# Queries from gated tokens with gate rows spread by DMA, and layer 0's routed scores and scaled routed values copied out of PSUM by ScalarE instead of VectorE

## Chip, core and metric

One core of one Trainium2 chip runs the whole program; nothing is shared with other cores. The metric is the device time of one execution in microseconds. The engines are TensorE (PE; PEld is its weight load), VectorE (DVE), ScalarE (ACT), GpSimd (POOL) and SyncE (SP, which only issues DMAs here).

## Reference

Two layers, each a token mixer and a routed feed-forward part, on 8 batches of 512 tokens of 128 features, in float32:

```
xn = layernorm(x)
x  = x + rwkv_scan(xn) + routed_attention(xn)        # layer 0: 16 heads of 8; 4 groups, 128 queries, 64 keys + a null key, 8 heads of 64
xn = layernorm(x)
x  = x + gated_state_scan(xn) + switch_head(xn)      # layer 1
# switch_head, 8 heads, 5 experts, DH 64, the 3 best of 5 by token and head:
ss_g, sd_g = sigmoid(x @ Ws) * top3, sigmoid(x @ Wd) * top3
q = einsum('bthed,bthe->bhtd', (x @ Wq), sd_g)       # 5 projections of a token, each times its gate, summed
k = einsum('bthed,bthe->bhtd', (x @ Wk), ss_g)
v = einsum('bthed,bthe->bhtd', (x @ Wv), ss_g)
attn = softmax(q * scale @ k^T);  out = attn @ v;  then Wo by expert, for the chosen experts
```

The gate is one number for a token, a head and an expert. It can be multiplied onto the projection (token by 512 outputs) or onto the token's 128 features ahead of the projection: the sum over experts is the same.

## The kernel before

The eight batches are a software pipeline. While layer 1 of batch i runs (`l1` stages), layer 0 of batch i+1 (`l0` stages) is put between its stages on each engine. Layer 1's order is `l1_slots()`: `emb`, then 60 chunks, then 32 heads-by-token-tile of attention (`att`), with `turn`, `z` and `fin` among them. Layer 0's place on each engine is the table `PLAN`: a slot number of layer 1 and the layer-0 stages that go there. Batch 0's layer 0 stands in `FIRST`, behind the preamble (p stages). Every engine runs its list strictly in order, with semaphores between engines.

A chunk (`l1_chunk`) is one matmul of a tile of 128 tokens with 512 columns of `wqkv_s`: one expert of keys, queries or values (4 tiles x 3 kinds x 5 experts = 60). It fills one of four PSUM banks (`YB`); DVE reads it, multiplies by the gates `sg` (L1704) and writes SBUF. For keys and values POOL adds the experts up (L765, `sum_add`). For queries DVE adds two of the experts (L1713) and PE transposes the three that are left (L1253) into one bank, where they add up; ACT copies that to `qT`. Keys are transposed once, after their sum (L1264). At most three gated tiles are in flight (`tr_part`, `q_add` and `sum_add` waits). The state scan of layer 1 (`l1_state`, L1663 to L1676) stands at DVE behind the fourth chunk.

Layer 0's pieces among the chunks are: `vr` and `kw` (four projections, L1074), `g` (L1088), `gq` and `gk` (transposes of gathered tokens, L1096, L1102), `small` (L1113 to L1117), then for each group `ax` (L1126) and `s` (L1133), whose bank DVE copies out in `se` (L1491). Later `vw` (L1177) is filled and DVE scales it into SBUF in `vwe` (L1535). `scan` (L1480) is two DVE scans of 512 steps for a pair of heads; it needs `kv` (L710, POOL), which needs `vb` from the DRAM scratch. SP issues those DMAs: `vre` writes `v` and `r` out (L622, L624), waits for both (`vr_sent`), and issues four loads of 512 KB (L617) that spread each row over 8 partitions; `kwe` loads the next `xTp` (L612) and `loadx` the next `xr` (L605).

## Time and profile before

| | us |
|---|---|
| median of 3 runs | 1521.68 (1521.11 to 1526.23) |
| the profiled execution | 1526.17 |
| its span, first to last instruction | 1524.3 |
| PE busy | 1390.7 (91%) |
| DVE busy | 1178.4 (77%) |
| POOL busy | 838.8 (55%) |
| ACT busy | 554.6 (36%) |

The profiled execution is 1.9 us longer than its span and 4.5 us above the median. Times within the trace count from the span's start. Busy times are sums of records; a line's share can be read against the span. A PE record of a matmul runs on into the next one, so that the distance of two starts, not the record's length, is what a matmul costs in a full stretch.

### The profile page before, as it was taken

What the parts mean: (1) busy time and instruction counts of PE and PEld (TensorE: products, weight loads), DVE (VectorE), ACT (ScalarE), POOL (GpSimd) and SP (SyncE); (2) the same over time, 40 slices, a digit from 0 to 9 for tenths busy, and PEclk for the clock granted to TensorE, in tenths of its full rate; (3) what the DMA queues carried; (4) which work ended last, traced back from release to release, by engine and by line L of the source; (5) the groups of instructions that cost most, each with busy time, mean ns of one, the idle gap of its engine ahead of it and who ended that gap; (6) DMA issues with size and microseconds to landing.
All of it is one profiled execution on the core that took longest, in us unless ns stands there. A gap on an engine that the chain in (4) does not pass through costs nothing.

```text
span 1524.3 us, 24129 instructions
## 1 busy us (share of the span) xinstructions
PE 1390.7 (91%) x8983; PEld 920.4 (60%) x8983; DVE 1178.4 (77%) x2064; ACT 554.6 (36%) x1230; POOL 838.8 (55%) x590
## 2 busy tenths in 40 slices
PE   4578899999999899999999899999999899998987
PEld 1377555774567555774567555774567555774465
DVE  6847777878877977878877977787878877878743
ACT  1221212642155312642165312642155312640164
POOL 0245276565656575566656575655656576543622
PEclk8689999999999999999999999999999999999999
DMA  9620020203020120203020120203020120200000
GB/s 307 189 66 11 24 61 0 57 12 90 1 56 2 44 58 1 56 12 90 1 56 2 45 57 1 57 12 90 0 57 1 39 63 1 57 1 8 0 2 8
DMA packets 35989, 64.45 MB, mean 42 GB/s; under 512 B 4305, under 2 KB 21922, under 8 KB 35234
## 3 DMA queue, kind: packets, MB, share of 16 engines
q1 hardware_dynamic: 31728, 51.13, 12.7%
q10 hardware_dynamic: 2610, 8.63, 1.6%
q0 software_dynamic: 1536, 3.15, 0.7%
q8 instruction: 73, 1.20, 0.3%
q14 instruction: 42, 0.34, 0.1%
HBM read 52.15 MB, written 10.75 MB: 41 GB/s over the span
## 4 chain that ended last, share of the span: by engine, by line
PE 71%; DVE 18%; issue 4%; ACT 4%; POOL 2%; ACTq 1%; DMA 0%; SPq 0%; DVEq 0%; POOLq 0%
PE bank L1239 23%; PE bank L1277 8%; PE bank L1285 8%; PE bank L1300 7%; DVE vb L1480 3%; PE bank L1126 3%; DVE yg L1746 3%; PE bank L1253 3%; PE bank L1074 2%; PE bank L1197 2%; PE bank L1144 2%; PE bank L1188 2%; PE bank L1177 1%; POOL lp L692 1%; DVE nmax L1724 1%
## 5 line engine op out<-in xcount | busy, mean ns | idle before, releaser
L1239 PE MATMUL bank<-wqkv_s,x2T 128*128 128x512 f32 x960 | 452.1, 600 | 9.4 <-DVE yg L1704 5.8
L1239 PEld LDWEIGHTS bank<-wqkv_s,x2T 128*128 128x128 f32 x960 | 170.4, 191 | 175.6 <-issue 139.0
L1704 DVE TENSOR_TENSOR yg<-bank,sg 128x512 f32<-128x512 f32 x336 | 221.3, 682 | 67.6 <-PE bank L1239 36.3
L1724 DVE TENSOR_REDUCE nmax<-bank 128x1 f32<-128x512 f32 x256 | 169.7, 679 | 103.9 <-PE bank L1277 103.9
L957 ACT ACTIVATE pr<-bank,nmax 128x512 f32<-128x512 f32 x256 | 175.9, 687 | 65.9 <-DVE nmax L1724 64.2
L848 ACT ACTIVATE pt<-bank 128x512 f32<-128x512 f32 x256 | 153.0, 598 | 112.2 <-PE bank L1285 110.2
L765 POOL TENSOR_TENSOR vv<-vv,yg 128x512 f32<-128x512 f32 x88 | 111.4, 1266 | 119.4 <-DVE yg L1704 112.4
L1285 PE MATMUL bank<-ident,pr 128*128 128x128 f32 x1024 | 165.8, 285 | 1.5 <-DVE yg L1746 1.5
L1277 PE MATMUL bank<-kT,qT 64*128 64x256 f32 x1024 | 146.1, 404 | 13.6 <-ACT pr L957 11.1
L1285 PEld LDWEIGHTS bank<-ident,pr 128*128 128x128 f32 x1024 | 109.0, 141 | 76.2 <-issue 57.3
L1300 PE MATMUL bank<-pt,vv 128*64 128x128 f32 x2048 | 140.2, 279 | 7.7 <-ACT pt L848 7.7
L765 POOL TENSOR_TENSOR oo<-oo,yg 128x512 f32<-128x512 f32 x88 | 119.7, 1360 | 42.2 <-DVE yg L1704 33.9
L779 POOL TENSOR_TENSOR yg<-yg 128x640 f32<-128x640 f32 x48 | 73.0, 1542 | 112.8 <-DVE yg L1746 112.8
L1300 PEld LDWEIGHTS bank<-pt,vv 128*64 128x64 f32 x2048 | 109.3, 136 | 30.5 <-issue 19.0
L692 POOL TENSOR_TENSOR lp<-lp,aa 128x512 f32<-128x512 f32 x40 | 53.3, 1348 | 125.9 <-ACT lp L857 125.9
L1277 PEld LDWEIGHTS bank<-kT,qT 64*128 64x128 f32 x1024 | 89.8, 187 | 49.8 <-ACT pr L957 18.9
L1746 DVE TENSOR_TENSOR yg<-bank,winr 128x1280 f32<-128x1280 f32 x64 | 92.4, 1486 | 32.9 <-issue 14.9
L1480 DVE TENSOR_TENSOR_SCAN vb<-dec,vb 128x512 f32<-128x512 f32 x64 | 114.6, 1831 | 0.8 <-POOL vb L710 0.8
L710 POOL TENSOR_TENSOR vb<-vb,kf 128x1024 f32<-128x1024 f32 x32 | 85.0, 2656 | 15.9 <-DMA vb<-v_scratch 15.9
L848 ACT ACTIVATE ax<-bank 128x512 f32<-128x512 f32 x64 | 38.3, 598 | 151.4 <-PE bank L1126 135.6
L848 ACT ACTIVATE kT<-bank 128x512 f32<-128x512 f32 x32 | 19.1, 596 | 197.2 <-PE bank L1264 197.2
L765 POOL TENSOR_TENSOR vv<-vv,pr 128x512 f32<-128x512 f32 x40 | 61.7, 1542 | 51.6 <-DVE pr L1704 48.0
(264 smaller groups left out, 2338.0 us busy)
## 6 DMA issues: line engine op xcount, KB each, us to landing
vb<-v_scratch SPq DMA_DIRECT2D x32, 512.0 KB, 5.9
rb<-r_scratch SPq DMA_DIRECT2D x32, 512.0 KB, 7.3
wqkv_s<-in_wqkv_dram ACTq DMA_DIRECT2D x1, 3840.0 KB, 13.3
xr<-in_x_dram SPq DMA_DIRECT2D x8, 256.0 KB, 10.2
v_scratch<-vb SPq DMA_DIRECT2D x8, 256.0 KB, 2.0
r_scratch<-rb SPq DMA_DIRECT2D x8, 256.0 KB, 2.0
xTp<-xT_scratch SPq DMA_DIRECT2D x8, 256.0 KB, 9.9
out_dram<-x SPq DMA_DIRECT2D x8, 256.0 KB, 2.3
```

Source lines behind the costliest of these rows:

```text
L710: gp.tensor_tensor(vb[:, q % 2, :, :], vb[:, q % 2, :, :], kf[:, :].unsqueeze(1).broadcast_to((P, 2, T)), ALU.mult).then_inc(kv_done, 1)
L765: gp.tensor_tensor(dst, dst, gated(c), ALU.add).then_inc(sum_add, 1)
L848: act.activation(dst, src, ACT.Copy, scale=scale).then_inc(banks.free_sem(unit), 1)
L957: act.activation(pr[:, a % 4, :], YB.bank(f"s{a}")[:, :], ACT.Exp, bias=nmax[:, a:a + 1], accum_out=den[:, a:a + 1]).then_inc(y_act, 1)
L1239: pe.matmul(bk[:, :], x2T[:, t * P:(t + 1) * P], wqkv_s[:, kind, e, :], start=True, stop=True)\
L1277: mm = pe.matmul(banks[hp][:, ks], qT[rows, c, t * P:(t + 1) * P], kT[rows, c, ks], start=True, stop=True)
L1285: mm = pe.transpose(bk[:, c * P:(c + 1) * P], pr[:, n % 4, c * P:(c + 1) * P], ident[:, :])
L1300: mm = pe.matmul(OBK[hp * DH:(hp + 1) * DH, h // 2 * P:(h // 2 + 1) * P], vv[:, c, k:k + DH], pt[:, (n - 1 + hp) % 4, c, :], start=(c == 0 ...
L1480: dve.tensor_tensor_scan(v1, dec[:, :], v1, 0.0, ALU.mult, ALU.add).then_inc(scan_done, 1)
L1704: dve.tensor_tensor(gated(c).rearrange("p (h d) -> p h d", h=H), YB.bank(f"y{c}")[:, :].rearrange("p (h d) -> p h d", h=H), g5[:, t, 1 if ...
L1724: dve.tensor_reduce(nmax[:, a:a + 1], YB.bank(f"s{a}")[:, :], X, ALU.max, negate=True)\
L1746: dve.tensor_tensor(yg[:, :].rearrange("p (h e d) -> p h e d", h=H, e=E)[:, h4], TB.bank(f"o{t}")[:, :].rearrange("p (h d) -> p h d", h=H) ...
```

## The change

Keys and values keep their 40 chunks. Queries are made another way, in 20 steps j (4 pairs of heads x 5 experts). The normalised tokens are transposed once into a PSUM bank (`x2`) and stay there; the gates `sg` are transposed (`gt`), copied by ACT, written to a DRAM scratch, and SP loads for each step the gate rows of two heads, spread over all 128 partitions (512 KB, L681 of the new kernel) into one of five slots. DVE multiplies both halves of a slot by the tokens in PSUM (128x1024, L1764), and PE multiplies two blocks of 64 weight columns with them (L1340) and adds up the five experts in the bank, already transposed. A slot is loaded again once its step's matmuls are done. The chunks' ring has three banks instead of four. The order of chunks is new, and `PLAN` and `FIRST` are new numbers for it. The `se` and `vwe` copies go from DVE to ACT.

```diff
-    return c // (KINDS * E), (KEY, QUERY, VALUE)[c // E % KINDS], c % E
+KV_ORDER = ((KEY, 0), (KEY, 1), (VALUE, 0), (KEY, 2), (VALUE, 1), (KEY, 3), (VALUE, 2), (VALUE, 3))
+Q_BLOCKS = ((12, 3), (15, 2), (18, 3), (21, 2), (25, 3), (28, 2), (32, 3), (35, 2))
...
+            def gates_in(j):                                              # SP
+                c, e = divmod(j, E)
+                two = gt_d[now[0]].rearrange("(c j e) t -> c e j t", j=2, e=E)[c, e]
+                sp.dma_start(slot_of(j).rearrange("p (j t) -> p j t", j=2), two.unsqueeze(0).broadcast_to((P, 2, T)))\
+                  .then_inc(gx_in[j % NSLOT], 16)
+            def l1_chunk(n):                                              # SP
+                if n == GT_AT:
+                    sp.wait_ge(*YB.was_read("gt"))
+                    sp.dma_start(gt_d[now[0]], gT).then_inc(gt_sent, 16)
+                    sp.wait_ge(gt_sent, at(gt_sent) + 16)
+                    for j in range(NSLOT):
...
+                        if j == NSLOT - 1:
+                            sp.wait_ge(st_ready, at(st_ready) + 1)
+                        gates_in(j)
+                if n < NCHUNK and chunk_kind(n)[1] == QUERY and step_of(n) + NSLOT < NSTEP:
+                    sp.wait_ge(*step_done(step_of(n)))
+                    gates_in(step_of(n) + NSLOT)
...
+                    for hp in range(2):                                   # PE
+                        h = 2 * c + hp
+                        mm = pe.matmul(bk[hp * DH:(hp + 1) * DH, :], wqkv_s[:, QUERY, e, h * DH:(h + 1) * DH],
+                                       slot_of(j)[:, hp * T:(hp + 1) * T], start=(e == 0), stop=(e == E - 1))
...
+                    dve.wait_ge(gx_in[j % NSLOT], at(gx_in[j % NSLOT]) + 16 * (j // NSLOT + 1))
+                    xg2 = slot_of(j).rearrange("p (j t) -> p j t", j=2)
+                    dve.tensor_tensor(xg2, YB.bank("x2")[:, :].unsqueeze(1).broadcast_to((P, 2, T)), xg2, ALU.mult)\
+                       .then_inc(qx_mul if j + 1 < NSTEP else x2_read, 1)
...
-                if kind == QUERY and e in TAKES:
-                    dve.tensor_tensor(gated(c), gated(c), gated(c - 1), ALU.add).then_inc(q_add, 1)
...
+            def l0_se(g):                                                 # ACT
+                copy(f"s{g}", RB, sel[:, g * H * NK:(g + 1) * H * NK], RB.bank(f"s{g}")[:, :])
+            def l0_vwe(g):                                                # ACT
+                act.wait_ge(sig_ready, at(sig_ready) + 1)
+                copy(f"vw{g}", RB, vw[:, g % 2, :, :].rearrange("p c d -> p (c d)"), RB.bank(f"vw{g}")[:, :], smt[:, n:n + 1])
...
-    "SP": ((0, "vre loadx kwe wsum.0 wsum.1"),),
+    "SP": ((5, "vre"), (22, "kwe"), (45, "loadx wsum.0 wsum.1")),
```

SP's list of a batch in the middle of the program was, before, two writes, four loads and the loads for the next batch (`v_scratch<-vb` and so on):

```order
51 L622 DMA v_scratch<-vb 128x512
52 L624 DMA r_scratch<-rb 128x512
53 L617 DMA vb<-v_scratch 128x1x1024
54 L617 DMA rb<-r_scratch 128x1x1024
55 L617 DMA vb<-v_scratch 128x1x1024
56 L617 DMA rb<-r_scratch 128x1x1024
57 L605 DMA xr<-in_x_dram 128x4x128
58 L612 DMA xTp<-xT_scratch 128x512
```

Now the same list of SP has the gates' write and five gate loads (`pt`, `yg` and `pr` are slots) ahead of it, and more of them behind:

```order
65 L687 DMA gt_scratch<-xn 40x512 [waits y_act]
66 L681 DMA pt<-gt_scratch 128x2x512 [waits pv_done,gt_sent]
67 L681 DMA pt<-gt_scratch 128x2x512
68 L681 DMA yg<-gt_scratch 128x2x512 [waits t_fill]
69 L681 DMA yg<-gt_scratch 128x2x512
70 L681 DMA pr<-gt_scratch 128x2x512 [waits st_ready]
71 L664 DMA v_scratch<-vb 128x512 [waits r_act]
72 L666 DMA r_scratch<-rb 128x512 [waits r_act]
73 L659 DMA vb<-v_scratch 128x1x1024 [waits vr_sent]
77 L681 DMA pt<-gt_scratch 128x2x512 [waits tr_part] x2
78 L681 DMA yg<-gt_scratch 128x2x512 [waits tr_part] x2
80 L654 DMA xTp<-xT_scratch 128x512 [waits r_fill,dif_ready,af_ready]
```

The `v` write has moved behind five loads, and the second round of gate loads stands behind the `vb` and `rb` loads.

DVE's list of the new kernel, at the place where the first scan stands (`sm` and `sel` are the `small` copies, L1764 a step's multiplication, L1778 a chunk's gating):

```order
409 L1764 TENSOR_TENSOR pt<-bank,pt 128x1024 [waits gx_in1]
410 L1778 TENSOR_TENSOR oo<-bank,sg 128x512 [waits y_fill,t_fill]
411 L1764 TENSOR_TENSOR yg<-bank,yg 128x1024 [waits gx_in2]
412 L1778 TENSOR_TENSOR yg<-bank,sg 128x512 [waits y_fill,sum_add]
413 L1778 TENSOR_TENSOR pr<-bank,sg 128x512 [waits y_fill,sum_add]
414 L1571 COPY sm<-bank 128x40 [waits r_fill]
415 L1573 COPY sel<-sm 128x32 [waits r_dve]
416 L1567 SCALAR_TENSOR_TENSOR vb<-dec,vb 128x512 [waits kv_done,dec_ready]
417 L1567 SCALAR_TENSOR_TENSOR vb<-dec,vb 128x512
418 L1764 TENSOR_TENSOR yg<-bank,yg 128x1024 [waits gx_in3]
```

Before, DVE's scan stood nine chunk gatings behind `sm` and `sel`; now it stands right behind them and ahead of step 8's multiplication.

PE's list of the new kernel between that step's predecessors and the steps that follow (L1327 is a key or value chunk, L1203 is `ax`):

```order
542 L1340 MATMUL bank<-pt,wqkv_s 64x512 [waits qx_mul,t_act]
544 L1340 MATMUL bank<-pt,wqkv_s 64x512 [waits qx_mul]
546 L1340 MATMUL bank<-yg,wqkv_s 64x512 [waits qx_mul]
548 L1327 MATMUL bank<-wqkv_s,x2T 128x512 [waits y_dve] x3
549 L1203 MATMUL bank<-xk,A_s 128x64 [waits r_dve]
551 L1340 MATMUL bank<-yg,wqkv_s 64x512 [waits qx_mul]
553 L1340 MATMUL bank<-pr,wqkv_s 64x512 [waits qx_mul]
```

Steps 5 to 7 are followed by three chunks and `ax`, and then by steps 8 and 9. Each step waits for DVE.

## Rows read from the trace of the kernel before

**Rows 1.** The page's part 1: busy time of all engines, share, instructions.
```profile
PE 1390.7 (91%) x8983; PEld 920.4 (60%) x8983; DVE 1178.4 (77%) x2064; ACT 554.6 (36%) x1230; POOL 838.8 (55%) x590
```

**Rows 2.** Busy time by window, one batch: PE, PEld, DVE, ACT, POOL, clock, DMA share, GB/s.
```profile
521.00:692.40 171.40, 162.90 (x1062) 107.17 (x1061) 138.94 (x228) 67.39 (x150) 105.06 (x72) 1.00 0.14 36
```

**Rows 3.** Waits of PE in that batch: for whom, us in total, times, longest.
```profile
PE bank L1074 <- ACT kf L848: 1.3, 1, 1.3
...
PE bank L1239 <- DVE yg L1704: 0.4, 1, 0.4
```

**Rows 4.** Timeline of PE from 520 us: start, length, what ran.
```profile
520.42 4.03 PE L1239 MATMUL bank<-wqkv_s,x2T 128*128 128x512 f32 x9
...
533.20 1.12 PE L1074 MATMUL bank<-lp,projw_s 128*128 128x512 f32 x2 [1.30 <-ACT kf L848]
...
535.02 0.60 PE L1253 MATMUL bank<-ident,yg 128*128 128x128 f32 x4
535.45 1.02 PE L1239 MATMUL bank<-wqkv_s,x2T 128*128 128x512 f32 x2
...
538.05 1.06 PE L1088 MATMUL bank<-projw_s,lp 128*128 128x128 f32 x8
...
546.05 0.28 PE L1113 MATMUL bank<-u_s,xq 128*128 128x9 f32 x2
...
548.07 5.42 PE L1239 MATMUL bank<-wqkv_s,x2T 128*128 128x512 f32 x12
...
558.51 1.90 PE L1126 MATMUL bank<-xk,A_s 128*128 128x64 f32 x16
```

**Rows 5.** Timeline of PE: one `vw`, two 64-column halves, two passes each.
```profile
637.68 1.03 PE L1177 MATMUL bank<-M_s,xk 128*64 128x512 f32 x4
```

**Rows 6.** Groups by line: busy us, mean ns of one, idle before.
```profile
L1704 DVE TENSOR_TENSOR yg<-bank,sg 128x512 f32<-128x512 f32 x336 | 221.3, 682 | 67.6 <-PE bank L1239 36.3 <-PE bank L1253 27.5 <-POOL oo L765 2.1
...
L1480 DVE TENSOR_TENSOR_SCAN vb<-dec,vb 128x512 f32<-128x512 f32 x64 | 114.6, 1831 | 0.8 <-POOL vb L710 0.8
...
L1746 DVE TENSOR_TENSOR yg<-bank,winr 128x1280 f32<-128x1280 f32 x64 | 92.4, 1486 | 32.9 <-issue 14.9 <-PE bank L1309 14.3 <-DVE winr L1735 3.3
...
L1713 DVE TENSOR_TENSOR yg<-yg 128x512 f32<-128x512 f32 x64 | 64.3, 1004 | 2.2
...
L848 ACT ACTIVATE ax<-bank 128x512 f32<-128x512 f32 x64 | 38.3, 598 | 151.4 <-PE bank L1126 135.6 <-PE bank L1169 15.1
...
L1535 DVE TENSOR_SCALAR vw<-bank,smt 128x512 f32<-128x512 f32 x32 | 23.8, 744 | 17.0 <-PE bank L1177 17.0
...
L1491 DVE COPY sel<-bank 128x512 f32<-128x512 f32 x32 | 21.7, 680 | 7.3 <-PE bank L1133 7.3
...
L1486 DVE COPY sel<-sm 128x32 f32<-128x32 f32 x8 | 12.6, 1576 | 0.3
```

**Rows 7.** Timeline of DVE: the end of the state scan, then the fifth chunk.
```profile
528.28 1.32 DVE L1676 TENSOR_TENSOR_SCAN zst<-xn,pr 8x512 f32<-8x512 f32 x1
```

**Rows 8.** Timeline of SP's DMA queue.
```profile
526.38 0.33 SPq L622 DMA_DIRECT2D v_scratch<-vb  x1
528.19 0.32 SPq L624 DMA_DIRECT2D r_scratch<-rb  x1
530.20 0.52 SPq L617 DMA_DIRECT2D vb<-v_scratch  x1
```

**Rows 9.** Windows in DMA stretches; the last two columns are DMA share and GB/s.
```profile
534.00:540.00 6.00, 6.00 (x30) 3.78 (x29) 3.24 (x6) 1.45 (x3) 2.01 (x2) 1.00 1.02 240
18.00:22.00 4.00, 4.00 (x12) 1.25 (x12) 4.00 (x17) 0.90 (x2) 1.18 (x1) 1.00 1.01 392
31.40:32.40 1.00, 0.01 (x1) 0.00 (x0) 0.00 (x0) 0.00 (x0) 0.00 (x0) 0.50 0.44 72
541.60:542.40 0.80, 0.80 (x4) 0.32 (x4) 0.06 (x1) 0.66 (x2) 0.80 (x1) 1.00 1.05 254
```

**Rows 10.** DMA issues from 532 us: KB each, us from issue to landing.
```profile
xr<-in_x_dram SPq DMA_DIRECT2D x1, 256.0 KB, 10.0
```

More of the change, by code:

```diff
@@ L36 @@
 SCALE = DH ** -0.5
-TAKES = (2, 4)
-TURNED = tuple(e for e in range(E) if e + 1 not in TAKES)
 NCHUNK = NT * KINDS * E
@@ L221, in l1_slots @@
             add(0.5, "state")
[L222 to L224 removed]
+        if n >= NCHUNK - 1:
+            att(n - NCHUNK + 1)
+    for a in range(S_LAG + 1, NATT - H + F_LAG + 1):
         att(a)
@@ L929, in l1_chunk @@
             def l1_chunk(n):
-                for kind, u, lag in ((QUERY, "q", Q_LAG), (KEY, "k", K_LAG)):
+                if n == GT_AT:
+                    copy("gt", YB, gT, YB.bank("gt")[0:H * E, :])
+                for kind, u, lag in ((QUERY, "q", 0), (KEY, "k", K_LAG)):
                     c = n - lag
@@ L1225, in l1_emb @@
                     pe.wait_ge(p_ld2, 16 * N_LOADS_2)
+                bk = open_(YB, "x2")
+                for t in range(NT):
+                    mm = pe.transpose(bk[:, t * P:(t + 1) * P], xn2[:, t, :], ident[:, :])
+                mm.then_inc(y_fill, 1)
                 bk = open_(TB, "emb")
```

167 lines of the change are left out of this document (91 added, 76 removed), and 40 rows, old and new, of tables (FIRST, PLAN).

## Prediction, made before the changed kernel had run

> **What bounds the kernel now.** I read the page's busy line first [rows 1]: PE has 91% of the span and DVE 77%. Then the windows, a batch at a time: a batch in the middle takes 171.4 us and PE is busy for 162.9 of them [rows 2], at a granted clock of 1.00, the upper level of 2.4 GHz; 8.5 us are idle. So PE's own work sets the period, and a microsecond off PE's list is a microsecond off the batch, as long as no new wait takes it. The view of waits says where the idle time goes [rows 3]: 1.3 us for ACT's `kf` in layer 0's start, which is a chain of latencies, and 0.4 for DVE among the chunks. DVE (138.94) and POOL (105.06) have slack over the batch; the DMA engines have a share of 0.14. But the change puts its load on one stretch, so the timeline of that stretch has to be walked.
>
> **What PE saves.** In a full stretch the distance of starts is the cost. A group of four transposes of a query takes 535.45 - 535.02 = 0.43 us, and six chunks (twelve records) last 5.42 us with an end of 0.17 that runs on, (5.42 - 0.17)/6 = 0.87 us each; the 0.17 is what a group of 0.60 lasts beyond its 0.43 [rows 4]. Of these groups there are 12 in a batch (4 tiles x 3): 5.2 us go. Two groups of four transposes come (`x2`, `gt`), by the same row 0.43 each. A query step is two matmuls with 64 weight columns on 512 moving ones; the trace has that shape in `vw`, four records (two halves, two passes each) that last 1.03 us, against 1.02 for one ordinary chunk [rows 4, 5]. So the two halves run side by side and 20 steps cost what 20 chunks did. Net: 5.2 - 0.9 = 4.3 us of PE a batch.
>
> **What DVE, ACT and POOL get.** DVE loses 20 gatings of 682 ns and 8 adds of 1004 ns (64 in 8 batches), 21.7 us [rows 6]. It gets 20 multiplications of 128x1024 with one operand in PSUM. The nearest rows are the same kind at 512 elements, 682 ns, and at 1280, 1486 ns; on the line between them 1024 elements take 1.20 us, 24.0 in all. With the eight layer-0 copies gone (4 of 680 and 4 of 744 ns, 5.7 us) DVE has 3.4 us less over the batch, but among the chunks it has 2.3 us more. ACT gets the eight copies at 598 ns, the row of its other copies of 128x512 [rows 6], and one for `gt`: 5.4 us on an engine with 67.39 of 171.4 busy [rows 2]. I cost that at nothing on the path; the cover is ACT's idle time, and if each `vwe` came just ahead of an exponential it would cost 0.6 us four times, 2.4 us a batch. Against that stands DVE's relief in the attention part. I take 0.5 us a batch as gained there (bounds 0 and the 3.0 of the four `vwe` copies at 744 ns). POOL has the same adds; only their order changes.
>
> **What the DMA gets, and what is late.** This is the dear part. A gate load is 512 KB. Bounds from the trace: 392 GB/s with the DMA engines full in the preamble, so 1.34 us; 240 GB/s in the `vb` and `rb` loads, which spread a row over 8 partitions, so 2.18 us; and `xTp`, read from scratch in rows of 2 KB as here, 254 GB/s, so 2.06 us, with the share at 1.05 [rows 9]. I take 2.06, the row with the same size of piece and between the other two. The queue serves what is issued in order: `xr`, issued behind the four loads, needs 10.0 us to land [rows 10].
>
> Let T be the start of the first chunk, 520.0 (five chunks of 0.87 end near 524.4 [rows 4]). Layer 0's chain ends with the fourth projection at 533.2 + 0.96 = T+14.2, which the change doesn't touch. Behind it PE has three chunks, the first key transpose (0.43), two chunks, `g` (0.89): step 0 could start at T+19.8, and with steps 0 to 2, the second key transpose, three chunks, `gq`, steps 3 and 4, three chunks, `gk` (0.22) and `small` (2.0, by 548.07 - 546.05 [rows 4]), step 5 at T+32.4 and step 7 at T+34.1.
>
> Now SP. ACT's copy of `gt` stands right ahead of its copy of `v`, whose write went out at T+6.4 [rows 8], so I put the gates' write at T+5 (an estimate); a write of this queue lands 2.0 us after its issue: `r` at 528.19, and the loads waiting for it at 530.20 [rows 8]. Four loads are issued from T+7.3, the fifth waits for the state scan, which ends at 529.60, T+9.6 [rows 7]. Data flow from about T+8.6, five loads, to T+18.9. The writes of `v` and `r`, issued before at T+6.4 and T+8.2 [rows 8], now go out at T+10.4 behind the fifth load and their data behind all five: 512 KB at 392 GB/s are 1.4 us, and 1.2 go until they are confirmed (the 2.0 less the transfer), T+21.5. Then the four `vb` and `rb` loads, 4 x 2.18, from T+22.8 to T+31.5. The loads for steps 5, 6 and 7 lie behind them: data to T+33.6, 35.7, 37.7, landed 0.3 later, and DVE's multiplication of the last ends at T+39.2. Step 7 could have started at T+34.1: **5.1 us of wait for PE**.
>
> The next wait follows from it. Behind step 7 PE has three chunks and `ax` (1.74), 4.4 us in all with the step itself 5.2. DVE in that time gates two chunks (1.2), copies `small` (0.2 and 1.58), scans twice (2 x 1.83) and multiplies step 8 (1.2) [rows 6]: 7.8 us. With the multiplication of step 9 behind one more gating, PE loses **3.7 us** at steps 8 and 9. The wait for DVE that was there (0.4) goes. From step 10 on the loads keep up: ten or eleven chunks of 0.87 and `ax` or `s` pass for five loads, 10.3 us.
>
> | for a batch with layer 0 beside it | us |
> |---|---|
> | PE's work | -4.3 |
> | wait for steps 5 to 7 | +5.1 |
> | wait behind the scan | +3.7 |
> | old wait gone, DVE's relief | -0.4, -0.5 |
> | sum | +3.6 |
>
> Seven such batches give +25.2. The last batch has no layer 0 and no `vb` loads beside it; there the 4.3 are saved and about 1.4 lost to loads of 2.06 against steps of 0.87: -2.9. In all +22.3 on the profiled execution, 1526.2 to 1548.5; the median stands 4.5 lower, so **1544 us**.
>
> **Rivals.** *The loads come in time (faster).* The same walk with 1.34 us for a gate load and the 2.18 of the `vb` loads as measured: the fifth load ends at T+15.3, the writes are confirmed at T+18, the `vb` loads end at T+28, step 7's load at T+32.0 and its product at T+33.5, ahead of T+34.1. The first wait is nothing, the second 2.9. The sum is -4.3 + 2.9 - 0.9 = -2.3 for seven batches and -4.3 for the last, 1501 at the median. If DVE's scan is hidden too, it is -5.2 for each of eight, 1480. For it: PE's work is shorter beyond doubt, and writes and larger loads do move at 392. Against it: both kinds of load out of scratch move at 240 to 254. It decides at about 1.7 us for a load.
>
> *Nothing to be measured.* Between the two, near 1.7 us a load, the waits eat what PE saves: 1521. What can be told from no change is 0.5%, 7.6 us.
>
> *All partitions read the same row (slower by far).* All sixteen DMA engines read the same 4 KB of DRAM for one load. In the preamble the per-partition copies of a 512-byte row go by at 72 GB/s at a share of 0.44 [rows 9], which is 164 GB/s if the engines were full: 3.2 us a load. Then 20 gate loads and four others take 64 + 9 + 2 us from T+8.6, until T+84, where the last step would be due near T+68: 16 us a batch, some 1650. Its start decides at 2.4 us a load, where the twenty don't fit. The Trainium skill, DMA: Bandwidth & Descriptors, section Latency and other measured facts, has a rule that speaks for this one: streams of the partitions in lock step, with rows a large power of two apart, fall to half the rate, which it puts down to their meeting in the same HBM channels. The 240 of the `vb` loads beside 392 agrees in kind.
>
> *ACT becomes the bound in attention* by the copies that it gets: 2.4 us a batch, 19 us on top of any case; I count it in the ranges.
>
> **How the numbers follow.** The queue jam with waits of more than half a percent: 0.38, its own range 1530 to 1572. The load near or under 1.5 us, so that most of PE's saving stays: 0.36 (1480 to 1514). No measurable change: 0.18. The same-row case: 0.08. Faster 0.36, same 0.18, slower 0.46. The range leaves out the best tenth (the full saving with every wait hidden) and the dearest tenth: 1491 to 1585.
>
> **What would show it.** Transposes of queries gone and PE's busy time down by some 35 us; L1340 at 1.03 us for four records; L1764 near 1.20 us; gate loads at 240 to 254 GB/s with a share of 1.0 from T+8 to T+40; the wait for steps 5 to 7 put down to L1764, and DVE's idle time ahead of it to `gt_scratch`; then a wait of PE behind L1567. `vb` landing 9 to 10 us after `v` is issued. The prediction is wrong if DVE doesn't stand idle for the loads of steps 5 to 7, if a load takes 1.4 us, or if DVE, with its 2.3 us more among the chunks and one bank less ahead of it, makes PE wait all along the stretch instead of at these two places.

## The result

The changed kernel takes **1508.41 us**, the median of 5 runs (1504.96 to 1513.16); the kernel before took 1521.68, also of 5 (1521.11 to 1526.79). The ratio is 0.9904, with a 95% interval of 0.9879 to 0.9930: faster by 1%, where the prediction had 1.5% slower.

The profiled execution of after took 1504.96 us with a span of 1503.1; that of before 1526.17. The two profiles differ by 21.2 us, the medians by 13.3; the rest is what executions of one kernel differ by. The profile of after is of the fastest of its five, that of before of the second slowest. The head of the page of after answers to [rows 1]:

```profile
span 1503.1 us, 24146 instructions
PE 1373.9 (91%) x8972; PEld 862.4 (57%) x8972; DVE 1152.0 (77%) x1936; ACT 594.8 (40%) x1302; POOL 843.7 (56%) x590
```

PE is still the engine with 91%, but its busy time fell by 16.8 us, not by the 35 predicted.

**Where the 21.2 us come from.** The copy `wins<-rk` is the last thing ahead of a batch's first gated chunk, so its eight starts cut the span into a head, seven batches and a tail. Its row in before and in after (columns: count, duration, first and last start):

```profile
L1655 DVE COPY wins<-rk x8: 235/235/237, 178.0 to 1378.3; 128x160 f32<-128x160 f32 x8
```
```profile
L1733 DVE COPY wins<-rk x8: 234/235/239, 169.7 to 1361.0; 128x160 f32<-128x160 f32 x8
```

The head is 8.3 us shorter. A batch lasts (1361.0 - 169.7)/7 = 170.2 us against 171.5: 1.3 less, 9.0 in seven. The tail, 1503.1 - 1361.0 = 142.1 against 146.0, is 3.9 shorter. So more than a third of what the profiles show comes ahead of the first batch's layer 1, a place of which the prediction didn't speak at all. Not all of it belongs to the change. PE's wait for `sel` in the first batch ends at 132.06 before and at 130.01 after; but the old code, up to there the same, has it at 129.97 in the profile of `first_alone` (the lines stand with that experiment). So some 2 of the 8.3 us are how the preamble went in one execution. The tail is no firmer: the same code takes 146.0 us before and 149.0 in the profile of `first_alone`, at granted clocks of 0.96 and 0.94, and 142.1 after and 145.7 in that of `late_pair`, at 0.98 and 0.95. It is 3 to 4 us shorter either way, with as much between two executions.

**A batch in the middle.** The same batch as in [rows 2] (columns: window, its length, busy time and count of PE, PE's weight loads, DVE, ACT and POOL, the granted clock, the share of the DMA engines, GB/s):

```profile
511.28:681.54 170.26, 161.70 (x1062) 100.43 (x1060) 136.25 (x212) 72.22 (x159) 105.78 (x72) 1.00 0.31 98
```

PE's busy time went from 162.9 to 161.7. Where [rows 3] had waits for a chunk, PE now waits five times for a query step (L1340), 2.7 us in all; these five stand one by one in the walk below. The longest wait of before is gone in return, and others are shorter, so PE is idle for 8.6 us, as it was. That longest one of before was (for whom, us in total, times, longest)

```profile
PE bank L1277 <- ACT pr L957: 1.4, 1, 1.4
```

**The walk of the prediction, step by step.** The first chunk of this batch starts at 508.99, which is T. SP's queue of after, as in [rows 8] (start, time on the queue, what it issues):

```profile
514.08 0.32 SPq L687 DMA_DIRECT2D gt_scratch<-xn  x1
515.85 0.87 SPq L681 DMA_DIRECT2D pt<-gt_scratch  x2
...
520.40 0.36 SPq L681 DMA_DIRECT2D pr<-gt_scratch  x1
520.80 0.60 SPq L664 DMA_DIRECT2D v_scratch<-vb  x1
...
527.91 0.52 SPq L659 DMA_DIRECT2D vb<-v_scratch  x1
```

The loads leave at T+6.9 (predicted 7.3), the fifth at T+11.4 (10.4), and the two writes stand behind it as foreseen. But they are confirmed, and the `vb` loads issued, at T+18.9, not at T+21.5 and later. The price of a gate load says why. Windows of after, which answer to [rows 9] (the last column is GB/s):

```profile
530.00:539.00 9.00, 9.00 (x37) 3.69 (x32) 5.63 (x8) 1.74 (x4) 6.79 (x6) 1.00 1.01 233
544.50:549.50 5.00, 4.41 (x17) 2.16 (x18) 4.97 (x7) 0.24 (x1) 3.35 (x2) 1.00 1.05 388
```

The first row is that of the `vb` and `rb` loads, 233 GB/s. The other is gate loads: 388 GB/s (386 in the 4.5 us before it), 524288 bytes in **1.35 us**, where the prediction took 2.06. And the steps on PE and DVE (with the idle time ahead of each and its releaser in brackets):

```profile
528.51 1.94 PE L1340 MATMUL bank<-pt,wqkv_s 128*64 128x512 f32 x8
...
542.11 1.08 PE L1340 MATMUL bank<-pt,wqkv_s 128*64 128x512 f32 x4 [0.41 <-DVE pt L1764]
543.36 1.08 PE L1340 MATMUL bank<-pt,wqkv_s 128*64 128x512 f32 x4 [0.17 <-DVE pt L1764]
545.09 1.08 PE L1340 MATMUL bank<-yg,wqkv_s 128*64 128x512 f32 x4 [0.65 <-DVE yg L1764]
...
551.46 1.08 PE L1340 MATMUL bank<-yg,wqkv_s 128*64 128x512 f32 x4 [0.78 <-DVE yg L1764]
553.18 1.08 PE L1340 MATMUL bank<-pr,wqkv_s 128*64 128x512 f32 x4 [0.65 <-DVE pr L1764]
```
```profile
540.74 2.57 DVE L1764 TENSOR_TENSOR pt<-bank,pt 128x1024 f32<-128x1024 f32 x2 [4.87 <-DMA pt<-gt_scratch]
...
546.94 3.35 DVE L1567 TENSOR_TENSOR_SCAN vb<-dec,vb 128x512 f32<-128x512 f32 x2
550.21 1.19 DVE L1764 TENSOR_TENSOR yg<-bank,yg 128x1024 f32<-128x1024 f32 x1
```

Step 0 starts at T+19.5 (predicted 19.8) and step 5 could have at T+32.7 (32.4). Both waits are at the two places foreseen, DVE stands idle 4.9 us for the load, and the scan lies ahead of step 8's product. Only the sizes are others: the first wait is 1.2 us (0.41 + 0.17 + 0.65), not 5.1, the second 1.4 (0.78 + 0.65), not 3.7.

### The profile page after: what moved, and what is told of

Same layout as the page of the kernel before. It is cut to its first block, busy times and chain, and to the rows that moved or that the text cites. A ratio compares the mean times of both kernels' runs of the same rounds, so it can differ in the third digit from the quotient of the medians.

```text
span 1503.1 us, 24146 instructions
## 1 busy us (share of the span) xinstructions
PE 1373.9 (91%) x8972; PEld 862.4 (57%) x8972; DVE 1152.0 (77%) x1936; ACT 594.8 (40%) x1302; POOL 843.7 (56%) x590
## 4 chain that ended last, share of the span: by engine, by line
PE 68%; DVE 17%; DMA 6%; issue 5%; ACT 2%; POOL 1%; ACTq 1%; SPq 0%; DVEq 0%; POOLq 0%
PE bank L1327 13%; PE bank L1364 9%; PE bank L1372 8%; PE bank L1387 7%; PE bank L1340 7%; DMA pt<-gt_scratch 5%; PE bank L1203 3%; PE bank L1265 2%; PE bank L1151 2%; PE bank L1254 2%; PE bank L1274 2%; PE bank L1221 2%; DVE yg L1814 2%; PE bank L1210 2%; DVE sg L1716 1%
## 5 line engine op out<-in xcount | busy, mean ns | idle before, releaser
L1327 PE MATMUL bank<-wqkv_s,x2T 128*128 128x512 f32 x640 | 305.5, 607 | 3.5 <-DVE yg L1778 3.5
L1327 PEld LDWEIGHTS bank<-wqkv_s,x2T 128*128 128x128 f32 x640 | 114.7, 192 | 146.1 <-issue 100.5
L1034 ACT ACTIVATE pr<-bank,nmax 128x512 f32<-128x512 f32 x256 | 175.9, 687 | 40.8 <-DVE nmax L1792 40.7
L830 POOL TENSOR_TENSOR vv<-vv,pr 128x512 f32<-128x512 f32 x88 | 113.0, 1285 | 70.4 <-DVE pr L1778 68.0
L1778 DVE TENSOR_TENSOR pr<-bank,sg 128x512 f32<-128x512 f32 x168 | 114.2, 684 | 43.7 <-PE bank L1327 43.7
L830 POOL TENSOR_TENSOR oo<-oo,pr 128x512 f32<-128x512 f32 x80 | 107.4, 1343 | 31.2 <-DVE pr L1778 26.9
L1567 DVE TENSOR_TENSOR_SCAN vb<-dec,vb 128x512 f32<-128x512 f32 x64 | 105.6, 1690 | 7.7 <-POOL vb L775 7.7
L1764 DVE TENSOR_TENSOR pt<-bank,pt 128x1024 f32<-128x1024 f32 x64 | 77.7, 1215 | 33.2 <-DMA pt<-gt_scratch 32.5
L830 POOL TENSOR_TENSOR oo<-oo,yg 128x512 f32<-128x512 f32 x48 | 61.0, 1272 | 67.7 <-DVE yg L1778 64.5
L775 POOL TENSOR_TENSOR vb<-vb,kf 128x1024 f32<-128x1024 f32 x32 | 75.0, 2354 | 14.4 <-DMA vb<-v_scratch 14.4
L782 POOL TENSOR_TENSOR vb<-vb,rb 128x1024 f32<-128x1024 f32 x32 | 81.6, 2561 | 2.4 <-DVE vb L1567 2.3
```

The source lines that it names most:

```text
L830: gp.tensor_tensor(dst, dst, gated(c), ALU.add).then_inc(sum_add, 1)
L1034: act.activation(pr[:, a % 4, :], YB.bank(f"s{a}")[:, :], ACT.Exp, bias=nmax[:, a:a + 1], accum_out=den[:, a:a + 1]).then_inc(y_act, 1)
L1327: pe.matmul(bk[:, :], x2T[:, t * P:(t + 1) * P], wqkv_s[:, kind, e, :], start=True, stop=True)\
L1567: dve.tensor_tensor_scan(v1, dec[:, :], v1, 0.0, ALU.mult, ALU.add).then_inc(scan_done, 1)
L1778: dve.tensor_tensor(gated(c).rearrange("p (h d) -> p h d", h=H), YB.bank(f"y{c}")[:, :].rearrange("p (h d) -> p h d", h=H), g5[:, t, 0, :, ...
```

## The experiments

Each kernel was timed against the kernel before on the same chip. That one took 1525.63 us beside `queries_only`, `copies_only`, `dear_loads` and `late_pair`, 1526.15 beside `queries_near` and `scan_late`, 1526.17 beside `first_alone`, `vwe_back` and `late_scan`; so kernels are compared by their ratios.

### A dearer load

`dear_loads`: the changed kernel, with a transfer of 256 KB from one scratch to another behind each gate load on the same queue.

```diff
+        fill_d = nc.dram_tensor("fill_scratch", (B * NSTEP, P, T), F32, kind="Internal").ap()
...
                   .then_inc(gx_in[j % NSLOT], 16)
+                sp.dma_start(fill_d[now[0] * NSTEP + j], xn_d[0:P * NT].rearrange("(p a) d -> p (a d)", p=P)).then_inc(fill_s, 16)
...
+            sp.wait_ge(fill_s, 16 * B * NSTEP)
```

> The changed kernel, and behind each gate load a DRAM to DRAM copy of 256 KB that nothing reads, on the same queue, so that a step costs the DMA engines some 0.7 us more: about the 2.06 us that the prediction took instead of the 1.35 that the trace of the changed kernel shows (386 GB/s). Theory (the prediction's mechanism with the price mis-sized): PE's wait at steps 5 to 7 grows from 1.2 us to 4 to 6, the batches from 170.3 to 173 to 175 us, and the time to 1528 to 1550. Rival (the walk was wrong as well, the queue's jam does not reach PE): under 1515.

Measured: **1544.72 us** (1543.50 to 1546.08), ratio 1.0126 (1.0099 to 1.0153). A gate load with its companion is 768 KB; where the DMA engines are full with them, they move at 390 GB/s, which is 2.0 us for the two. In the batch of the walk above, PE at step 5, and a window that reaches over this wait and behind it:

```profile
555.16 3.81 PE L1344 MATMUL bank<-pt,wqkv_s 128*64 128x512 f32 x8 [5.31 <-DVE pt L1768]
```
```profile
553.10:559.90 6.80, 4.74 (x12) 0.92 (x12) 5.31 (x6) 0.00 (x0) 0.37 (x1) 0.52 1.04 390
```

PE waits 5.3 us for step 5, until 555.16, and for 6.8 us from 553.1 on the granted clock is 0.52 in the mean, the lower level of 1.2 GHz, where it had been 1.00. PE had work for 4.7 us of them; at half the clock that is some 2.4 us lost on top of the wait. A batch is (1394.4 - 169.1)/7 = 175.0 us, 3.5 more than before, where the prediction's sum had 3.6. So the jam on the queue is real and reaches PE once a load costs 2 us: the theory holds, and what was wrong was the price put in. That the time falls on the forecast of 1544 is luck in part. PE's waits for query steps are 6.0 us here (5.3, and 0.7 at step 9) against the 8.8 that were forecast, its own work fell by less than forecast, and the clock's loss was in no term of the sum.

### What sets the rate of a load

`dma_rates` and `dma_forms` are programs of their own with nothing but transfers, in groups of five times 512 KB; they compute nothing of the reference. The forms of the loads:

```python
gates_d.rearrange("(c j e) t -> c e j t", j=2, e=5)[i % 4, i]    ->  .unsqueeze(0).broadcast_to((P, 2, T))        # (1)
plain_d                                                                                                          # (2)
pitch16_d[:, q * 2 * T:(q + 1) * 2 * T]                          ->  .unsqueeze(1).broadcast_to((16, 8, 2 * T))   # (3)
pitch18_d[:, q * 2 * T:(q + 1) * 2 * T]                          ->  .unsqueeze(1).broadcast_to((16, 8, 2 * T))   # (4)
pitch4_d                                                         ->  .unsqueeze(1).broadcast_to((16, 8, 2 * T))   # (5)
```

> A program of its own, DMA alone, that computes nothing of the reference. From a scratch in DRAM it makes groups of five loads of 512 KB, each group alone on the queue: (1) two rows of 2 KB for all 128 partitions, as a gate load; (2) 128 rows of 4 KB, a row for each partition, nothing spread; (3) 16 rows of 4 KB, 16 KB apart, each for 8 partitions, as the vb and rb loads; (4) the same 18 KB apart; (5) the same 4 KB apart, side by side. In the changed kernel (1) moved at 387 GB/s and (3) at 240. Theory A, it is the distance of the rows: (4) and (5) move near 390 and (3) at 240. Theory B, it is the spread over 8 partitions: (3), (4) and (5) are all near 240. Theory C, it is what else ran at the time (GpSimd and VectorE at work on the same memory): all five are near 390.

Nothing else runs beside them. One window of each group of `dma_rates`, in the order (1) to (5) (columns: length, POOL, PE's clock, share of the DMA engines, GB/s):

```profile
16.00:17.00 1.00, 0.00 (x0) 1.00 1.04 404
```
```profile
22.00:26.00 4.00, 0.00 (x0) 1.00 1.02 399
31.00:39.00 8.00, 0.00 (x0) 1.00 1.02 242
...
45.00:51.00 6.00, 0.00 (x0) 1.00 1.03 242
58.00:64.00 6.00, 0.00 (x0) 1.00 1.03 236
```

The load of two rows for all partitions goes as fast as one in which every partition has its own row, and the load of 16 rows, eight partitions each, at 0.6 of that, at any distance of the rows. So theory B holds: the 240 of [rows 9] belongs to its form, not to the scratch and not to the other engines. The rule of the Trainium skill that the prediction set beside it (DMA: Bandwidth & Descriptors, Latency and other measured facts: streams in lock step meet where their rows lie a large power of two apart) can't be the cause here, as rows side by side (4 KB apart) are as slow as rows 16 KB apart.

> A program of its own, DMA alone, that computes nothing of the reference; groups of five times 512 KB, each group alone on the queue. In dma_rates a load of two 2 KB rows for all 128 partitions moved at 394 to 404 GB/s, 128 rows of 4 KB at 392, and 16 rows of 4 KB, each for 8 partitions, at 243, whatever their distance in DRAM. What makes the last one slow? The groups here: (1) the 16 rows each for 8 neighbouring partitions, in pieces of 2 KB (two transfers a load); (2) one row of 4 KB for all 128 partitions; (3) 64 rows, each for two; (4) 4 rows, each for 32; (5) 16 rows, dealt out in turn, partition p taking row p modulo 16; (6) the 16 rows by a transfer of 8 partitions for each. Theory A, the order of the pieces: an engine gets pieces that meet at one place, so (5) and (6) differ from 243 and (1) does not. Theory B, the size of the piece with a re-read source: (1) is near 390, (2) near 243. Theory C, the count of rows that are re-read: the rate changes step by step from (3) over 16 rows to (4) and (2).

One window of each of its groups, in the order (1) to (6):

```profile
12.00:18.00 6.00, 0.00 (x0) 1.00 0.98 287
...
25.00:27.00 2.00, 0.00 (x0) 1.00 1.02 346
34.00:38.00 4.00, 0.00 (x0) 1.00 1.02 382
46.00:66.00 20.00, 0.00 (x0) 1.00 0.26 99
76.00:88.00 12.00, 0.00 (x0) 1.00 0.51 125
...
100.00:118.00 18.00, 0.00 (x0) 1.00 0.35 93
```

Pieces of 2 KB help a little (287), one 4 KB row for all moves at 346, 64 rows for two partitions each at 382: that is neither theory B nor a rate that changes step by step with the count of rows (theory C). Groups (4) and (5), with an outer axis of 4 and of 8, show something else, in the share: 0.26 and 0.51, so that only 4 and 8 of the 16 DMA engines had work, and 99 and 125 GB/s are left. The Trainium skill says so too (DMA: Bandwidth & Descriptors, Rules for kernel authors: an outermost axis of fewer than 16 keeps a transfer to at most that many engines), and the shares agree. Divided by the engines at work, the 16 rows dealt out in turn (5) move at 125/8 = 15.6 GB/s an engine, as slow as the 242/16 = 15.1 of the 16 rows in blocks, and the 4 rows (4) at 99/4 = 24.8, as fast as the plain load's 399/16 = 24.9. That speaks against theory A, the order of the pieces, though (5) wasn't measured on all engines. Group (6), a transfer for each row, kept the engines at work for 0.35 of the time and says nothing on it. Why sixteen rows for eight partitions each are slow stays open.

### The loads that aren't needed yet go last

`late_pair`: the changed kernel, with the second pair of `vb` and `rb` loads, for which GpSimd has no use until its first pair is worked off, issued behind the gate loads of steps 5 to 9.

```diff
                 sp.wait_ge(vr_sent, at(vr_sent) + 32)
-                for q in range(2):
-                    pair(vb, v_d, q, vb_in)
-                    pair(rb, r_d, q, rb_in)
+                pair(vb, v_d, 0, vb_in)
+                pair(rb, r_d, 0, rb_in)
+                if now[0] == 0:
+                    l0_second()
+
+            def l0_second():
+                pair(vb, v_d, 1, vb_in)
+                pair(rb, r_d, 1, rb_in)
...
-    "SP": ((5, "vre"), (22, "kwe"), (45, "loadx wsum.0 wsum.1")),
+    "SP": ((5, "vre"), (22, "second kwe"), (45, "loadx wsum.0 wsum.1")),
```

> The changed kernel, with the second vb and rb load of layer 0 issued behind the gate loads of steps 5 to 9 (with kwe) instead of ahead of them. VectorE's idle time of 4.9 us for the load of step 5 should go to under 1 us, since 1 MB (4.4 us at 240 GB/s) is taken out ahead of it. Theory: PE's waits at steps 5 to 7 (1.2 us in a batch) go, and those at steps 8 and 9 (1.4 us), which come from VectorE being late into its scan, shrink: 1.3 to 2.6 us a batch, 9 to 18 us in all, 1492 to 1500 us. Rival: steps 8 and 9 wait for the scan itself wherever it starts; then 1.2 us a batch or less, 1500 to 1507. Slower only if kv.1 comes late for scan.1.

Measured: **1484.09 us** (1480.38 to 1487.53), ratio **0.9720** (0.9686 to 0.9754), better than both kernels and than the 1492 to 1500 that were expected. A batch takes (1338.9 - 170.2)/7 = 167.0 us, 3.2 less than the changed kernel's. The longest of PE's waits in a middle batch is

```profile
PE bank L1156 <- ACT kf L918: 1.3, 1, 1.3
```

and none of them is for a query step: all 2.7 us are gone, the second wait with the first, although the scan has stayed where it was. DVE and PE at step 7, the last ahead of the scan, in `late_pair`:

```profile
535.97 1.21 DVE L1769 TENSOR_TENSOR yg<-bank,yg 128x1024 f32<-128x1024 f32 x1
```
```profile
538.76 1.03 PE L1345 MATMUL bank<-yg,wqkv_s 128*64 128x512 f32 x4
```

DVE's product is done at 537.18, 1.6 us before PE takes it. In the changed kernel PE waited for that product and took it as it came (543.82 + 1.22, PE at 545.09). The lead of 1.6 us covers the 1.4 that PE lost at steps 8 and 9.

### The scan's place

`scan_late` and `late_scan`: the changed kernel, and `late_pair`, each with DVE's first scan four slots later in `PLAN`.

```diff
-    "DVE": ((-1, "lerp"), (15, "ge"), (26, "smalle scan.0"), (50, "scan.1"), ...
+    "DVE": ((-1, "lerp"), (15, "ge"), (26, "smalle"), (30, "scan.0"), (50, "scan.1"), ...
```

> The changed kernel with one entry moved: VectorE's first scan of layer 0 stands four slots later, behind the multiplications of steps 8 and 9. The prediction's second wait (TensorE behind the scan at steps 8 and 9, foreseen 3.7 us, in the trace 1.4 a batch) is put to the test. Theory, it is the scan's 3.3 us that delay those products: the 1.4 us go, in seven batches 10 us, 1498, if nothing waits for the scan itself. Rival, it is the backlog of the late loads, the scan lying in VectorE's idle time: no change, 1508, or slower, as everything behind the scan is later.

> late_pair (the second pair of the vb and rb loads behind the gate loads of steps 5 to 9) together with the first scan four slots later. In late_pair TensorE no longer waits for a query step in a middle batch, so nothing is left that the scan could delay. Theory: the same as late_pair, 1480 to 1488, 0.972 of the kernel before. Rival, the scan is now in the way of the layer-0 products behind it: 1490 or more.

The expectation of `scan_late` puts the scan behind the products of steps 8 and 9. In the traces of both kernels it stands behind the product of step 8 and right ahead of that of step 9. DVE in `scan_late`:

```profile
549.48 1.21 DVE L1764 TENSOR_TENSOR yg<-bank,yg 128x1024 f32<-128x1024 f32 x1
...
551.21 3.35 DVE L1567 TENSOR_TENSOR_SCAN vb<-dec,vb 128x512 f32<-128x512 f32 x2
554.48 1.19 DVE L1764 TENSOR_TENSOR pr<-bank,pr 128x1024 f32<-128x1024 f32 x1
```

Measured: `scan_late` 1509.20 us (ratio 0.9892, 0.9867 to 0.9917), the same as the changed kernel's 0.9904. PE still waits for L1340 in the middle batch, at step 5 and at step 9:

```profile
544.64 3.37 PE L1340 MATMUL bank<-pt,wqkv_s 128*64 128x512 f32 x8 [1.60 <-DVE pt L1764]
...
555.73 1.08 PE L1340 MATMUL bank<-pr,wqkv_s 128*64 128x512 f32 x4 [1.35 <-DVE pr L1764]
```

The first is for the late load. Step 8 has no wait in this batch, and step 9, whose product now comes behind the scan, has 1.35 us instead of 0.65. So the run moved the second wait and did not take the scan out of it; a kernel with the scan behind both products was not run. `late_scan` took 1491.88 us, ratio 0.9764 (0.9747 to 0.9782), 0.4% above `late_pair` with intervals that just touch: its batch is 167.8 us, and step 9 waits 0.8 us behind the scan again. The time is in the range of the rival there.

Taken together: with the loads in time and the scan ahead of step 8 PE doesn't wait; with the scan between 8 and 9 it waits for step 9, the loads late or in time. As far as these runs show, the second wait in the changed kernel comes of two things together, a DVE without a lead, because step 5's load came late, and the scan's 3.3 us ahead of step 8's product.

### The copies, and the queries, alone

`queries_only`: the changed kernel with all eight copies on DVE. `copies_only`: the kernel before with the eight on ACT. In both I put the copies into the lists by hand, so each is the half with one placement of the copies, and the changed kernel's new `PLAN` belongs to neither alone. `queries_near` moves one copy of `queries_only` ahead of a scan, and two others a slot; `vwe_back` gives DVE the four value copies alone.

```diff
 queries_only -> queries_near, DVE's list
-(42, "se.0"), (50, "scan.1"), (52, "se.1"), (64, "se.2"), (68, "se.3 soft.0")
+(41, "se.0"), (50, "se.1 scan.1"), (63, "se.2"), (68, "se.3 soft.0")
 changed kernel -> vwe_back, DVE's list
-(81, "scan.2"), (83, "scan.3"), (92, "gn1"), (95, "gn2 root.0 root.1"), (96, "root.2"), (97, "selT")
+(79, "vwe.0"), (81, "scan.2"), (83, "scan.3"), (88, "vwe.1"), (92, "gn1"), (93, "vwe.2"), (95, "gn2 root.0 root.1"), (96, "root.2"), (97, "vwe.3 selT")
```

> The change's queries, with the se and vwe copies left at VectorE as before. The changed kernel gained 21 us in its profile: the first batch's layer 1 starts 8.3 us earlier, each middle batch is 1.3 us shorter, the last stretch 3.9 us. Theory A: the batches' gain is the queries' (12 groups of transposes less), and the earlier start comes from the copies or from the clock ahead of it. Then this kernel has batches of 170.2 to 170.7 us, a last stretch of 142 to 143, and about 1509 to 1516 us. Theory B (rival): VectorE's relief by the copies is what shortens the batches, since queries alone load it more among the chunks. Then the batches are 171.5 or longer here, and the time is 1520 or more.

> The kernel before, with the se and vwe copies (32 + 32 of 128x512) at ScalarE instead of VectorE, in the same slots. Theory A: nothing in the batches, 171.3 to 171.6 us each, and the time is within 0.3% of before (1517 to 1526) unless the start of layer 1 moves; if the copies are what moved the start by 8 us, it starts at 169 to 171 here too and the time is 1512 to 1516. Theory B: the batches get shorter by 1 us or more, 1513 or less without the start's move.

> Queries from gated tokens and gate rows by DMA, the eight layer-0 copies left on VectorE as in queries_only, but three of the four score copies take other places in VectorE's order: the second now stands ahead of the second scan, not behind it (queries_only: TensorE waited 3.1 us a batch for these copies, and its batch was 7.2 us longer than the changed kernel's). Theory, the copies' place behind the scan is what made queries_only slow, with a lower granted clock after each wait: the 3.1 us and most of the clock's loss go, 1520 to 1540. Rival, VectorE's load among the tokens is what counts wherever the copies stand: it stays within 10 us of queries_only, 1560 or so.

> The changed kernel with the four value copies given back to VectorE, in the places that queries_near has for them; the four score copies stay on ScalarE. queries_near has both kinds on VectorE and a batch of 175.1 us against 170.2 of the changed kernel, and its layer 1 starts 5 us later. Theory, it is the score copies among the tokens that cost the batch (VectorE is short of time there), and the value copies cost the start: a batch of 170 to 171.5 us, the start at 175 to 178, 1513 to 1523 in all. Rival, the value copies in the attention part cost as much: a batch of 172.5 or more, 1533 or more. The prediction's price, 0.5 us a batch for all eight: 1512.

| kernel | median us | ratio (95%) | head | batch | tail |
|---|---|---|---|---|---|
| before | 1521.68 | 1 | 178.0 | 171.5 | 146.0 |
| changed | 1508.41 | 0.9904 (0.9879 to 0.9930) | 169.7 | 170.2 | 142.1 |
| queries_only | 1568.69 | 1.0253 (1.0201 to 1.0306) | 179.0 | 177.4 | 146.3 |
| queries_near | 1546.70 | 1.0138 (1.0095 to 1.0180) | 174.9 | 175.1 | 143.3 |
| vwe_back | 1528.66 | 1.0014 (1.0001 to 1.0028) | 178.4 | 172.5 | 148.7 |
| copies_only | 1540.40 | 1.0090 (1.0055 to 1.0125) | 170.2 | 174.2 | 148.9 |

(The profile of `vwe_back` is of the longest of its ten executions; its head and batch, not its tail, are what I use.)

Neither half gained anything in the places where I put the copies. In `queries_only` PE waits for the score copies:

```profile
PE bank L1195 <- DVE sel L1570: 3.1, 2, 2.0
```

The second score copy stood behind a scan of 3.35 us on DVE. The three moves of `queries_near` brought 22 us, less than was hoped for (1520 to 1540 was expected), and yet its batch is 4.9 us longer than that of the changed kernel, which has the eight copies on ACT and nothing else different. By the ratios the two kernels differ by some 36 us, 5 of them in the head and 1 in the tail, which leaves 4.2 a batch. `vwe_back` divides this: by its profile 2.3 us a batch for the value copies and 2.6 for the score copies. But that execution is 7.8 us longer than the kernel's median, and by the ratio (17 us over the changed kernel, 9 of them in the head) the value copies cost little more than 1 us a batch; the score copies are the larger part. Its time lies between the two that were expected. With the value copies on DVE the wait of before for ACT's `pr` is back, and with the score copies there as well PE waits for one of these too. From the waits of `vwe_back` and of `queries_near`:

```profile
PE bank L1359 <- ACT pr L1029: 1.5, 2, 0.8
```
```profile
PE bank L1195 <- DVE sel L1570: 1.4, 1, 1.4
```

The other 2.0 us of the 4.9 are in PE's busy time, 163.9 us in that batch against 161.6, at a granted clock of 0.99 against 1.00; I have not taken them apart. The prediction had put the eight copies at a gain of 0.5 us a batch.

On ACT alone, in the old kernel, they did harm: the batch of `copies_only` has

```profile
PE bank L1285 <- ACT pr L965: 2.5, 2, 1.3
PE bank L1196 <- ACT vw L848: 1.4, 1, 1.4
```

where before had 1.4 us for `pr` and none for `vw`. The waits for `vw` and `pr` are 2.5 us longer (1.4 and 1.1), the batch 2.7: about what the prediction feared from copies ahead of exponentials (2.4 us a batch), though more than half of it is for a value copy itself. Both expectations had this kernel no slower than before. Whether a better place in ACT's list would avoid it was not tried.

### The first batch

`first_alone`: the kernel before, with one step of DVE moved in the list of the first batch alone. There layer 0 runs by itself. `selT`, four comparisons, stood between the first value copy and the second:

```diff
-        "sums.0 sums.1 gn2 root.0 vwe.0 root.1 root.2 selT vwe.1 vwe.2 vwe.3 x0 join ln "
+        "sums.0 sums.1 gn2 root.0 vwe.0 root.1 root.2 vwe.1 vwe.2 vwe.3 selT x0 join ln "
```

> The kernel before, with one step moved in VectorE's list for the first batch alone, whose layer 0 has no layer 1 beside it: the four comparisons of selT (4.7 us) stand behind the four value copies, not between the first and the second. Question: why does layer 1 of the first batch start at 178.0 us before and at 169.7 after? In all profiles with the value copies on ScalarE it starts at 169 to 170, with them on VectorE at 175 to 179. Theory, TensorE waits for the second value copy behind selT (2.2 us) and the granted clock falls behind that wait: the start comes 4 to 8 us earlier, 1518 to 1522 in the time of a kernel whose runs beside it take 1526. Rival, the start varies with the granted clock of the preamble, not with this wait: no change of the median.

DVE and PE of the kernel before, at that place:

```profile
136.65 4.71 DVE L1471 TENSOR_SCALAR rb<-iota,at_q 128x512 f32<-128x512 f32 x4
```
```profile
132.06 0.27 PE L1164 MATMUL bank<-ident,sel 128*32 128x128 f32 x1 [1.21 <-POOL sel L724]
...
142.27 1.67 PE L1188 MATMUL bank<-vw,ax 128*128 128x128 f32 x8 [2.19 <-DVE vw L1535]
```
```profile
142.70:149.50 6.80, 6.80 (x26) 4.41 (x25) 0.75 (x1) 1.47 (x3) 5.43 (x6) 0.50 0.14 40
```

The comparisons end at 141.36, the value copy behind them at 142.02, and PE has waited 2.2 us for it. Behind the wait the granted clock is 0.50 for 6.8 us in which PE was busy throughout: 3.4 us more. PE's last work ahead of the wait was 2.2 us of spare transposes. Measured: **1519.89 us** (1518.07 to 1520.35), ratio 0.9951 (0.9936 to 0.9966). In its profile PE doesn't wait there, and the same window is at full clock:

```profile
129.97 0.27 PE L1164 MATMUL bank<-ident,sel 128*32 128x128 f32 x1 [1.20 <-POOL sel L724]
```
```profile
142.70:149.50 6.80, 6.71 (x48) 5.04 (x47) 3.00 (x6) 1.15 (x3) 5.57 (x6) 1.00 0.19 49
```

Its head is 170.6 us instead of 178.0. Of these 7.4 us, 2.1 were there already at the wait for `sel`, ahead of the moved entry, where the lists are the same: the preamble went faster in that execution. 5.3 are left behind it, next to the 2.2 + 3.4 = 5.6 read above. Counted from the wait for `sel` to layer 1, the kernels with `selT` ahead of the later value copies take 44.4 to 46.0 us (before, `queries_only`, `queries_near`, `vwe_back`), the others 39.7 to 40.7 (the changed kernel, `late_pair`, `copies_only`, `first_alone`). By the medians one entry of a list is worth 6.3 us in the old kernel, with no query touched: nearly half of the 13.3 that the change brought. In the changed kernel the value copies are on ACT and cannot stand behind `selT`.

### What a change of weight shape costs

`switch_cost` is a program of its own for PE alone, and computes nothing of the reference. Its main lines:

```python
def full(): pe.matmul(bank, ws[:, k, :], xs[:, k, :])
def pair(): for h in range(2): pe.matmul(bank[h * 64:(h + 1) * 64], ws[:, k, h * 64:(h + 1) * 64], xs[:, k + h, :])
48 x full;  48 x pair;  16 x (3 full, 3 pair);  48 x (full, pair)
```

> A program of its own, PE alone, that computes nothing of the reference. After 64 ordinary products of 128x128 on 512 columns that warm the engine, it runs 48 ordinary products in a row, then 48 pairs of 64-column halves, then 16 times three ordinary ones and three pairs, then 48 times one ordinary and one pair, with no wait between. Prediction's price: a pair costs what an ordinary product does and a change between them nothing, so every stretch has 0.87 us for a product. Theory of the switch (read off the changed kernel's trace, where the first product behind a pair took some 0.1 us more): each change costs about 0.1 us, so the stretch three and three has (3 x 0.87 + 0.1)/3 = 0.90, and the stretch one and one 0.97 or more. Rival, a pair is dearer in itself: 48 pairs in a row take over 0.90 each, and the mixed stretches lie at the mean of the two.

```profile
64.46 41.36 PE L47 MATMUL bank<-xs,ws 128*128 128x512 f32 x96
105.75 41.42 PE L53 MATMUL bank<-xs,ws 128*64 128x512 f32 x192
147.10 2.84 PE L63 MATMUL bank<-xs,ws 128*128 128x512 f32 x6
149.87 2.80 PE L69 MATMUL bank<-xs,ws 128*64 128x512 f32 x12
152.60 2.84 PE L63 MATMUL bank<-xs,ws 128*128 128x512 f32 x6
```

By distances of starts: (105.75 - 64.46)/48 = 0.860 us for an ordinary product, (147.10 - 105.75)/48 = 0.861 for a pair. Three and three take 152.60 - 147.10 = 5.50 us, where 6 x 0.860 is 5.16: **0.17 us for each change** from one shape to the other, against the 0.1 that was expected. The pairs are as cheap as predicted; the changes between them are not free. The Trainium skill has the rule that I passed over (TensorEngine Tiling (Array Packing), Key Properties: a change of tiling mode, not of tile alone, drains TensorE); the trace agrees with it, and 0.17 us is what it costs here. In a batch the 20 steps stand in 8 blocks among the chunks, 16 changes at most, 2.7 us.

## Why the prediction was wrong

By its own steps:

- **What PE saves**, -4.3 us a batch: the trace has -1.2 (162.9 to 161.7). That a pair of halves costs what a chunk does was right (0.861 against 0.860 us). The 16 changes of shape at 0.17, 2.7 us, were put at nothing; -4.3 + 2.7 = -1.6, which leaves 0.4 unexplained.
- **DVE's new multiplication**, 1.20 us by the line between 512 and 1280 elements: 1.21, right.
- **The price of a gate load**, "I take 2.06": **this is the step that failed.** It was taken from the row of `xTp`, with the same size of piece, though that row is not spread over partitions; measured 1.35, the lower of the two bounds. The prediction named 1.7 us a load as the point from which the sign turns, and with loads made dearer the kernel took 1544.72 us. It had also named a load of 1.4 us as a sign that it is wrong.
- **The order on SP's queue**, right in every place: the writes behind the fifth load, the `vb` loads behind the writes, the loads of steps 5 to 7 behind those. `late_pair` undoes just this and gains a further 1.9%.
- **The wait for steps 5 to 7**, +5.1: +1.2, where the rival with 1.34 us a load had it at nothing.
- **The wait behind the scan**, +3.7: +1.4, at the place foreseen. The mechanism holds as it was told, that this wait follows from the first: with the loads in time it is gone, the scan in its place (`late_pair`). What was too large was DVE's list from step 7's product to step 8's, 6.4 us and not 7.8: `sel<-sm` took 0.65 us there and not 1.58, the two scans 3.35 and not 3.66. PE's list beside it was longer, 5.6 us and not 5.2. In the rival's walk, where the loads come in time, a second wait of 2.9 us was left standing; in `late_pair` there is none.
- **ACT and DVE**, -0.5 for the copies: -4.9 by the profiles of `queries_near` and the changed kernel, -4.2 by their ratios. This is the second step that was mis-sized, past its bound of 3.0. With all copies on DVE, as `queries_near` places them, the new queries cost 175.14 - 171.47 = +3.7 us a batch, next to my +4.1 for them without that term, and by another composition: cheap loads, but a small saving on PE and waits for copies and `pr`. So the sign was turned by two sizes, the load and the copies; with either undone, in the form that was run, the kernel is slower than before (`dear_loads` 1.0126, `queries_near` 1.0138).
- **The head of the program** was left out of the sum. It gave -8.3 in the profiles; about 5 of them come from `selT` ahead of the value copies, as `first_alone` shows, and 2 are the preamble's own spread between executions.
- **The last batch**, -2.9: the tail is 3.9 shorter, with 3 us between two profiles of the same code.
- **The clock**: I read 1.00 in the middle batch and let it be. Beside the wait of 5.3 us in `dear_loads` it cost some 2.4 us more, behind the wait of 2.2 us in the first batch 3.4.

The rival *the loads come in time*, 1501 us (1480 to 1514), holds the result. Its price of a load is right, but its sum is -2.3 us a batch where the profiles have -1.3, it counts 4.3 of saving on PE where there is 1.2, and it has nothing for the copies and the head: that the time fits so well is luck too. The one of the same row for all partitions is refuted: that form is among the fastest.

What stays open: why sixteen rows for eight partitions each load at 240 GB/s; where 2 of the 4.9 us of the copies go; and why DVE's copy `sel<-sm`, the same instruction in both kernels, takes 1.77 us in most batches before and 0.65 after.

## What to carry to other kernels

A price that decides the sign should be looked for in a row of the same form, not of the same size; where there is none, both bounds are equally near, and a short program with that transfer alone settles it. When transfers share one queue, ask of each when its data is used: the `vb` and `rb` pair that nobody needed yet stood ahead of gate rows that PE was waiting for, and cost more than the whole change had gained. Before you read an experiment, look in its trace for where the moved piece now stands: a slot number is not a place. Look at the first batch of a pipelined kernel on its own: there is nothing beside it to hide what stands in the wrong place in a list.
